# Two shared tiles at the end of a mixture of experts, three half slots at its head, and scans over two slots

## The chip, the core and the metric

One core of a Trainium2 chip runs the whole program. Its engines work side by side and are ordered by semaphores alone: TensorE (PE, with its weight loads PEld), VectorE (DVE), ScalarE (ACT), GpSimd (POOL) and SyncE (SP, which only issues transfers here). The metric is the device time in microseconds, as the median of several runs.

## What is computed

Two layers on 1024 tokens (4 sequences of 256) of 256 features, in float32. Each layer is x + s · silu(ffn), on normalised rows. The first is latent attention with 16 heads times a second attention of 16 small heads. The second is a recurrence times a mixture of 8 experts, top 1, with a shared expert for all tokens. The change touches the second, and the loads and order around it:

```python
# recurrence, over time (axis 1), feature axis cumsum
k = x @ W_z.T + b_z
log_z, log_coeffs = -softplus(-k), -softplus(k)
log_values = concat([log_h0, log_z + g_log(x @ W_h.T + b_h)], axis=1)
a_star = pad(cumsum(log_coeffs, axis=-1))
log_h = a_star + cumlogsumexp(log_values - a_star, axis=1)
log_h = (log_h - log_h.mean()) / std(log_h, ddof=1)      # over everything
s = layernorm(exp(log_h)[:, 1:] + x)
# mixture
gate = sigmoid(max(x @ router_w.T)); e = argmax(x @ router_w.T)
ffn = silu_mul((x*gate) @ w_gate_up[e]) @ w_down[e] + silu_mul(x @ shared_gate_up) @ shared_down
```

## The kernel before, in words

**Attention (0 to 285 us).** It is all written out in an order per engine. SyncE's list loads w_z and w_h when the first attention's last turns are done, and experts 0 and 1 when the second's results are back (line 370).

**Between (285 to 309).** For four pairs of tiles VectorE finishes the first layer and normalises, TensorE turns the tiles (`turned`), ScalarE copies them to xnT. TensorE makes eight products of the recurrence (`recurrent_inputs(0..7)`, 128 x 512, two matmuls in four passes each, in banks KH) and the router's (`router`). VectorE (718 to 761) makes from them the winners, each token's rank among its expert's (a product of ones and a triangle, s_rank), the positions pos_i, and the experts of the blocks, eid_i. GpSimd multiplies each tile by its gate (`gated`) and scatters the eight tiles to sorted_rows in DRAM. Rows are sorted by expert, in blocks of 64. SyncE loads the shared expert and six others.

**The slots (from 309).** M = 20 slots follow, one list per engine, m = 0 to 19. A slot is one 128-row unit of work for the experts:
- slots 0 to 2 (`halves`): the lower 64 rows of tiles 0 to 5, two tiles at a time, shared expert;
- slot 3: the whole of tile 7, shared expert;
- slots 4 to 18 (A0 = 4, LASTB = 18, `is_block`): block k = m - 4, 64 sorted rows for one expert, and in the other half of the array the upper 64 rows of tile k with the shared expert (k up to 5), or a block of expert k - 7's own rows (k from 7);
- slot 19: the whole of tile 6.

In slot m TensorE does gate_up(m) (a gate half and an up half), down(m - 2), the turning of a coming block's rows (`rows_in`), turn_inner(m - 1) and `piece(m)`. ScalarE does silu of the gate (`gate(m)`), the copy of the block's turned rows (rope_feat in the trace), from slot 5 on the copy of the turned inner rows of m - 1 (before that VectorE does it), and its piece. VectorE does the product with silu (`inner_rows`, L769), the row numbers, the copy of down's result (`out_rows(m - 2)`, which gives s_acc) and its piece. Down(m) waits for s_acc m, as there is one bank for results. GpSimd scatters the block's results to token_rows in DRAM (L1061). SyncE loads the next block when its buffer is free.

The recurrence is cut into pieces that ride along, placed by CUM, SCAN, SUM, MEAN, SQUARE and BACK: the cumulative sum over features on TensorE (slots 4 to 7), maxima scans on VectorE (6 and 8), Exp on ScalarE and eight scans on VectorE (slot 9), Ln and the sum (10), the mean with a ones product (11), Square (12) and its ones product (13), the last Exp (14), four turnings back (15 to 18) and layernorm. Every engine's list is in order: an instruction that waits holds all behind it.

**The end.** When all blocks are scattered, SyncE gathers token_rows in four pieces. For each entry of LAST VectorE adds the gathered rows (`with_routed`, or `last_rows` for the tile in the last bank), ScalarE does silu, and VectorE multiplies and adds (`result`); one entry (BESIDE) is GpSimd's. SyncE writes out.

The experts' eight weights lie in EXP, which the attention uses too: expert 7's part holds keys and latent rows of the first attention.

Of the kernel before, what the change touches and what calls it, by code (L numbers as in the profile page):

```python
# [5 lines left out]
P = 128  # L6
NB, S, D = 4, 256, 256
# [49 lines left out]
def recurrent_kernel(nc, a, out, debug=None):  # L57
# [8 lines left out]
    with ctx:  # L66
# [287 lines left out]
        halves = lambda m: (2 * m, 2 * m + 1) if m < A0 - 1 else None  # L354
        tile_of = lambda m: 7 if m == A0 - 1 else 6
# [11 lines left out]
        def _(sp_):  # L367
# [70 lines left out]
            order = (0, 1, 2, 6, 7, 3, 4, 5)  # L438
# [31 lines left out]
            for n, (t, w) in enumerate(LAST):  # L470
                if n == BESIDE:
                    eng.wait_ge(sem("s_final_beside"), 1)
                else:
                    eng.wait_ge(sem("s_final"), n + (n < BESIDE))
                eng.dma_start(o_v[:, t:t + w, :], routed[:, t:t + w, :]).then_inc(sem("s_out"), 16)
# [4 lines left out]
        def _(dve):  # L480
# [345 lines left out]
            def piece(m):  # L826
# [19 lines left out]
                if m == SCAN:  # L846
                    dve.wait_ge(sem("s_scan_exp"), 1)
                    for f in range(DK):
                        for b in range(NB):
                            last = nc.vector.tensor_tensor_scan(steps4(kraw)[:, f, b, :], steps4(kpos)[:, f, b, :],  # L850
                                                                steps4(hseq)[:, f, b, :], 0.0, op0=ALU.mult, op1=ALU.add)
                    last.then_inc(sem("s_scan"), 1)
# [5 lines left out]
                if m == MEAN:  # L858
                    tell(tsc(small[:, 11, 0:1], ps[:, BD, D:D + 1], -1.0 / N, None, ALU.mult), "s_mean")
                if m == SQUARE:  # L860
                    tsc(small[:, 13, :], ps[:, BD, D:D + 1].broadcast_to([P, NT]), 1.0 / (N - 1), None, ALU.mult).then_inc(sem("s_varh"), 1)
                    dve.wait_ge(sem("s_rstd"), 9)
                    tell(tt(small[:, 15, 0:1], small[:, 14, 0:1], small[:, 11, 0:1], ALU.mult), "s_hscale")
                if BACK < m <= BACK + 4:
                    normed(m - BACK - 1)

            def early_piece(m):

                if BACK < m <= BACK + 4:
                    k = m - BACK - 1  # L870
                    dve.wait_ge(sem("s_hback"), k + 1)
                    tell(tt(x2[:, 2 * k:2 * k + 2, :], ps[:, B7, :].rearrange("p (t c) -> p t c", t=2), xn[:, 2 * k:2 * k + 2, :],
                            ALU.add), "s_hback_used")
                    variance(k, x2)
# [12 lines left out]
            early_piece(M - 1)  # L887
            out_rows(M - 2)
            piece(M - 1)
# [7 lines left out]
            def last_rows(t):  # L897
                dve.wait_ge(sem("s_down"), M)
                dve.wait_ge(sem(f"s_gathered{t // 2}"), 16)
                tt(y[:, t, :], ps[:, down_bank(M - 1), 0:D], routed[:, t, :], ALU.add).then_inc(sem("s_acc"), 1)  # L900
# [916 lines left out]
```

## Time and profile before

| | us |
|---|---|
| median of 3 runs | 466.57 (466.51 to 467.35) |
| the profiled execution | 466.43 |
| its span | 464.6 |
| TensorE busy (matmuls) | 431.3 (93%) |
| VectorE busy | 317.3 (68%) |
| ScalarE busy | 264.5 (57%) |
| GpSimd busy | 199.4 (43%) |

Times in the rows are microseconds from the span's start, each row is start and length; L and a number is the line. Matmuls of TensorE overlap, so the cost of a group is from its start to the next one's. What stands in brackets is how long the engine was idle before it, and who ended that. A float32 matmul is shown as several. The chain is followed back from the last instruction; "issue" is time in which nothing shown was waited for.

### The profile page before, as it was taken

Reading aid. Unit: us, or ns where it says so; the run is one execution under the profiler, and the core shown is the slowest. Engines: PE = TensorE matmul, PEld = TensorE weight load, DVE = VectorE, ACT = ScalarE, POOL = GpSimd, SP = SyncE. Lnnn points to the kernel's source line nnn. Section 1 sums busy time; section 2 is a strip of 40 time slices with the busy share of each in tenths; the row PEclk is TensorE's granted clock in tenths of the full one; section 3 lists DMA queues with packets and bytes.
Section 4 is the critical chain, followed back from the end, with each engine's and each line's share of the span. In section 5 each row is a group of like instructions: output and inputs, shape, how many; then the busy total and the mean of one; then the engine's idle time right before and its main releaser. Section 6 shows DMA issues by size and latency. Waiting matters only on the chain.

```text
span 464.6 us, 8569 instructions
## 1 busy us (share of the span) xinstructions
PE 431.3 (93%) x2620; PEld 272.2 (59%) x2620; DVE 317.3 (68%) x1054; ACT 264.5 (57%) x670; POOL 199.4 (43%) x277
## 2 busy tenths in 40 slices
PE   4999999999999999999999999999899996998981
PEld 2765556666766766767777878644344443444540
DVE  6299786767777778788998858575635467216647
ACT  2634536576676677788787753469822284462212
POOL 2078448678787767731111001066211582132222
PEclk9999999999999999999999999999999997999996
DMA  8891251737846110010000007899000100110024
GB/s 271 216 272 40 47 162 39 107 70 90 115 78 78 40 45 3 1 47 2 2 2 2 1 1 273 320 387 355 25 11 13 35 19 24 28 45 24 13 80 136
DMA packets 34572, 40.89 MB, mean 88 GB/s; under 512 B 9904, under 2 KB 28656, under 8 KB 34016
## 3 DMA queue, kind: packets, MB, share of 16 engines
q1 hardware_dynamic: 33392, 37.72, 31.6%
q0 software_dynamic: 992, 2.56, 1.6%
q8 instruction: 22, 0.36, 0.3%
q14 instruction: 22, 0.18, 0.1%
q10 hardware_dynamic: 144, 0.07, 0.0%
HBM read 26.76 MB, written 5.19 MB: 69 GB/s over the span
## 4 chain that ended last, share of the span: by engine, by line
PE 72%; DVE 9%; ACT 7%; issue 5%; POOL 3%; DMA 3%; SPq 1%; DVEq 0%; ACTq 0%; POOLq 0%
PE ps L1690 10%; PE ps L239 7%; PE ps L1561 6%; PE ps L232 6%; PE ps L1709 6%; PE ps L1328 5%; PE ps L231 4%; PE ps L1400 4%; PE ps L1451 4%; PE ps L1585 3%; PE ps L1364 3%; PE ps L1341 2%; PE ps L1498 2%; ACT MB L283 2%; PE ps L1358 2%
## 5 line engine op out<-in xcount | busy, mean ns | idle before, releaser
L273 POOL TENSOR_SCALAR MB<-MB,ri 128x128 f32<-128x128 f32 (+1 forms) x128 | 69.1, 554 | 33.5 <-DVE ri L265 33.0
L283 ACT ACTIVATE MB<-MB,mx 128x128 f32<-128x128 f32 (+1 forms) x128 | 57.1, 447 | 45.7 <-DVE mx L250 45.6
L283 ACT ACTIVATE R<-R,mx 128x128 f32<-128x128 f32 (+1 forms) x128 | 50.6, 446 | 12.2 <-DVE mx L250 11.9
L1690 PE MATMUL ps<-EXP,rope_feat 128*64 (+1 forms) x184 | 54.8, 598 | 2.0 <-DVE MB L769 1.4
L250 DVE CUSTOM_DVE_ANT_0 MB<-ps,tables 128x128 f32<-128x128 f32 (+1 forms) x128 | 40.4, 353 | 23.4 <-PE ps L232 23.0
L769 DVE TENSOR_TENSOR MB<-MB,ps 128x512 f32<-128x512 f32 x20 | 13.8, 688 | 47.4 <-ACT MB L1305 41.2
L250 DVE CUSTOM_DVE_ANT_0 R<-ps,tables 128x128 f32<-128x128 f32 (+1 forms) x128 | 40.3, 354 | 7.8 <-PE ps L232 7.5
L259 DVE COPY EXP<-ps 128x384 f32<-128x384 f32 x80 | 43.7, 548 | 1.8 <-PE ps L239 1.8
L1690 PE MATMUL ps<-SH,xnT 128*64 128x512 f32 (+1 forms) x112 | 40.1, 598 | 0.0
L1061 POOL DMA_INDIRECT token_rows<-MB,row_i x15 | 17.0, 1135 | 52.2 <-DVE MB L794 28.4
L1400 PE MATMUL ps<-EXP,y 128*128 128x512 f32 x64 | 33.3, 602 | 3.2 <-ACT xnT L1127 1.7
L1305 ACT ACTIVATE MB<-ps 128x512 f32<-128x512 f32 x20 | 11.9, 598 | 40.6 <-PE ps L1690 40.4
L1709 PE MATMUL ps<-EXP,MB 128*64 (+1 forms) x184 | 30.3, 391 | 4.9 <-DVE y L796 4.6
L1690 PEld LDWEIGHTS ps<-EXP,rope_feat 128*64 128x64 f32 x184 | 15.6, 136 | 32.5 <-issue 32.4
L1561 PE MATMUL ps<-SH,EXP 128*128 128x256 f32 x128 | 34.1, 382 | 0.0
L239 PE MATMUL ps<-ident,MB 128*128 128x128 f32 x192 | 31.7, 274 | 1.8 <-POOL MB L273 1.8
L239 PE MATMUL ps<-ident,R 128*128 128x128 f32 x192 | 31.4, 273 | 0.3 <-DVE EXP L259 0.3
L979 POOL CAST QS<-EXP 128x256 fp32r (+1 forms) x32 | 12.0, 403 | 44.2 <-PE ps L232 44.2
L950 POOL TENSOR_TENSOR R<-R,rope_feat 128x512 f32<-128x512 f32 x16 | 24.8, 1551 | 12.0 <-DMA R<-R 12.0
L926 POOL TENSOR_TENSOR rstd<-ve,half_neg 128x2 f32<-128x2 f32 (+2 forms) x12 | 8.5, 710 | 49.9 <-DVE ve L500 42.7
L239 PEld LDWEIGHTS ps<-ident,MB 128*128 128x128 f32 x192 | 24.5, 141 | 9.0 <-POOL MB L273 3.4
L1709 PEld LDWEIGHTS ps<-EXP,MB 128*64 128x64 f32 x184 | 17.4, 141 | 20.6 <-issue 14.7
(268 smaller groups left out, 1037.2 us busy)
## 6 DMA issues: line engine op xcount, KB each, us to landing
EXP<-in_w_gu SPq DMA_DIRECT2D x8, 1024.0 KB, 13.3
R<-R SPq DMA_DIRECT2D x64, 64.0 KB, 2.0
EXP<-in_w_dn SPq DMA_DIRECT2D x8, 512.0 KB, 13.0
EXP<-in_w_nope SPq DMA_DIRECT2D x1, 2048.0 KB, 10.9
EXP<-in_w_o SPq DMA_DIRECT2D x1, 2048.0 KB, 12.9
EXP<-xn SPq DMA_DIRECT2D x16, 128.0 KB, 4.6
EXP<-EXP SPq DMA_DIRECT2D x16, 128.0 KB, 4.9
sorted_rows<-EXP SPq DMA_DIRECT2D x1, 1536.0 KB, 7.5
```

The lines of the kernel that those rows point to most:

```text
L232: nc.tensor.matmul(bank[:, P:WIDE], c.q_of(odd, j, 2 * b + 1), c.k_of(j, b, S), start=True, stop=True)\
L239: last = nc.tensor.transpose(ps[:, TB[l % 2], k * P:(k + 1) * P], c.prob[l % c.prob_depth][:, k * P:(k + 1) * P], ident[:, :])
L250: last = nc.vector.tensor_tensor_reduce(out=c.scr[l % c.scr_depth][:, lo:hi], in0=ps[:, c.banks[u % c.depth], lo:hi], in1=mask[:, lo:hi], ...
L259: nc.vector.tensor_copy(c.turned(l), ps[:, TB[l % 2], 0:WIDE]).then_inc(c.s_pt, 1)
L273: last = nc.gpsimd.tensor_scalar(v[:, lo:hi], v[:, lo:hi], ri[:, at, k + q:k + q + 1], 1.0, ALU.mult, ALU.mult)
L283: last = nc.scalar.activation(c.prob[l % c.prob_depth][:, lo:hi], c.scr[l % c.scr_depth][:, lo:hi], ACT.Exp, bias=c.least(l, q), scale=-1. ...
L950: tt(v, v, rope_feat[:, 0, :].unsqueeze(1).broadcast_to([P, 2, S]), ALU.mult).then_inc(sem("s_cosine"), 1)
L1328: tr = lambda o, i_, k=P: nc.tensor.transpose(o, i_, ident[0:k, 0:k])
L1400: mm_(ps[:, QB[h], :], wcat0[:, n, at:at + P], qaT0[:, h * 512:(h + 1) * 512], start=True, stop=False)
L1561: ins = mm_(ps[:, bank, q * D:(q + 1) * D], xcT[:, n, t:t + P], wo_abs[:, n, :], start=(n == 0), stop=(n == NP - 1))
L1690: last = mm_(ps[r, bank[m % 2], :], rows(m, r, k), weight(m, r, k * 2 * FF + w * FF, FF), start=(k == 0), stop=(k == 1))
L1709: last = mm_(ps[r, down_bank(m), 0:D], part(innT_sb[m % 2], k, r), weight(m, r, DK * 2 * FF + k * D, D), start=(k == 0), stop=(k == 3))
```

## The change

The whole of tile 7 moves from slot 3 to the end: A0 is 3, blocks are in slots 3 to 17, and tiles 6 and 7 in slots 18 and 19. All slots but the halves so begin one number sooner, M stays 20. The recurrence's constants change as shown, and VectorE's pieces of the scans, the sum and the residuals stand at the start of the slot (`head_piece`), four scans in slot 10 and four in 11. In slots 1 to 4 VectorE copies the turned inner rows before the product with silu. The router's products stand one `recurrent_inputs` sooner, ScalarE's `tilde(3)` later. GpSimd copies the token numbers before it waits for the gates, and does no result. Expert 7 is loaded once the first attention is done.

```diff
-        A0 = 4
-        M = A0 + NBLK + 1
-        LASTB = M - 2
+        A0 = 3
+        M = A0 + NBLK + 2
+        LASTB = M - 3
-        CUM, SCAN, SUM, MEAN, SQUARE, BACK = 4, 9, 10, 11, 13, 15
-        LAST = ((0, 2), (2, 2), (4, 2), (7, 1), (6, 1))
-        BESIDE = 1
+        CUM, SCAN, SUM, MEAN, SQUARE, BACK = 4, 10, 12, 12, 13, 15
+        LAST = ((0, 2), (2, 2), (4, 2), (6, 1), (7, 1))
-        halves = lambda m: (2 * m, 2 * m + 1) if m < A0 - 1 else None
-        tile_of = lambda m: 7 if m == A0 - 1 else 6
+        halves = lambda m: (2 * m, 2 * m + 1) if m < A0 else None
+        tile_of = lambda m: m - LASTB + 5
...
-            order = (0, 1, 2, 6, 7, 3, 4, 5)
+            order = (0, 1, 2, 6, 3, 4, 5)
+            eng.wait_ge(mla.s_av, NP * NB)
+            weights(EXP[:, (E - 1) * FX:E * FX], a["w_gu"][E - 1], a["w_dn"][E - 1], "s_wexp")
...
+            def head_piece(m):
+                if m in (SCAN, SCAN + 1):
+                    f = m - SCAN
                     dve.wait_ge(sem("s_scan_exp"), 1)
-                    for f in range(DK):
-                        for b in range(NB):
+                    for b in range(NB):
...
+                if m == BACK + 1:
+                    residual(0)
+                if m == BACK + 2:
+                    residual(2)
...
-            for m in range(M - 1):
-                early_piece(m)
+            for m in range(LASTB + 1):
+                head_piece(m)
+                if 1 <= m <= EARLY:
+                    if m >= 2:
+                        out_rows(m - 2)
+                    inner_turned(m - 1)
                 inner_rows(m)
-                for k in blocks_in(m):
-                    row_numbers(k)
-                if m >= 2:
+                if m == BACK + 1:
+                    residual(1)
+                if m >= A0:
+                    for k in blocks_in(m):
+                        row_numbers(k)
+                if m > EARLY:
                     out_rows(m - 2)
-                if 1 <= m <= EARLY:
-                    inner_turned(m - 1)
                 piece(m)
-            out_rows(M - 3)
-            early_piece(M - 1)
-            out_rows(M - 2)
-            piece(M - 1)
+                if m == A0 - 1:
+                    for k in blocks_in(m):
+                        row_numbers(k)
+            residual(3)
+            out_rows(LASTB - 1)
+            normed(2)
+            out_rows(LASTB)
+            normed(3)
+            inner_rows(M - 2)
             inner_rows(M - 1)
...
-            dve.wait_ge(sem("s_acc"), M - 1)
+            dve.wait_ge(sem("s_acc"), M - 2)
             for t, tiles in LAST[0:3]:
                 with_routed(t, tiles)
+            last_rows(M - 2)
             result(0)
-            with_routed(7, 1)
-            last_rows(6)
+            result(1)
+            last_rows(M - 1)
             for n in range(2, 5):
                 result(n)
...
+            pool.wait_ge(sem("s_spr"), 4)
+            for t in range(NT):
+                nc.gpsimd.tensor_copy(gated_rows[t][:, D:RW], tokens[:, t:t + 1])
...
-            t, tiles = LAST[BESIDE]
-            v = slice(t, t + tiles)
-            pool.wait_ge(sem("s_g1"), BESIDE + 1)
-            tt(y[:, v, :], s1[:, v, :], y[:, v, :], ALU.mult).then_inc(sem("s_pool_chain"), 1)
...
-            turned_rows("s_xT1", "s_xnT1", range(6))
+            turned_rows("s_xT1", "s_xnT1")
...
             A(small[:, 18, :], small[:, 16, :], ACT.Exp, scale=-1.0).then_inc(sem("s_gate_exp"), 1)
+            tilde(3)
...
-                if m == SCAN:
+                if m == SCAN - 1:
                     act.wait_ge(sem("s_scan_in"), 1)
                     A(hseq, hseq, ACT.Exp)
...
                 if m == SCAN + 1:
-                    act.wait_ge(sem("s_scan"), 1)
+                    act.wait_ge(sem("s_scan"), 2)
                     A(kraw, kraw, ACT.Ln).then_inc(sem("s_scan_ln"), 1)
...
             recurrent_inputs(0)
-            recurrent_inputs(1)
             turned(4)
             turned(5)
-            recurrent_inputs(2)
             router((2, 3))
+            recurrent_inputs(1)
             turned(6)
             turned(7)
-            recurrent_inputs(3)
+            recurrent_inputs(2)
             pe.wait_ge(sem("s_xnT1"), NT)
             router((4, 5, 6, 7))
+            recurrent_inputs(3)
             recurrent_inputs(4)
-            recurrent_inputs(5)
...
+            recurrent_inputs(5)
             recurrent_inputs(6)
             recurrent_inputs(7)
...
+                if BACK <= m:
+                    turned_back((0, 2, 3)[m - BACK])
...
                 gate_up(m)
+                if m == BACK + 1:
+                    turned_back(1)
                 if m >= 2:
                     down(m - 2)
...
-            down(M - 3)
+            down(LASTB - 1)
+            turn_inner(LASTB)
+            gate_up(M - 2, ((0, BG),))
+            down(LASTB)
+            gate_up(M - 2, ((1, BU),))
+            gate_up(M - 1, ((0, BG),))
             turn_inner(M - 2)
-            gate_up(M - 1, ((0, BG),))
+            gate_up(M - 1, ((1, BU),))
             down(M - 2)
-            gate_up(M - 1, ((1, BU),))
             turn_inner(M - 1)
             down(M - 1)
```

The ones products stay in `piece(MEAN)` and `piece(SQUARE)` of TensorE, Square in `piece(MEAN + 1)` of ScalarE.

## Rows read from the trace of the kernel before

**Rows 1.** The page, part 4: chain that ended last, shares by engine
```profile
PE 72%; DVE 9%; ACT 7%; issue 5%; POOL 3%; DMA 3%; SPq 1%; DVEq 0%; ACTq 0%; POOLq 0%
```

**Rows 2.** Waits of TensorE, 280 to 466: us in total, times, longest
```profile
PE ps L1709 <- DVE y L796: 4.6, 1, 4.6
```

**Rows 3.** Chain, in order of time, 440 to 466: start, length, what
```profile
446.12 0.44 DVE MB L794
...
447.31 2.45 DMA token_rows<-MB,row_i
...
451.06 3.59 DMA R<-token_rows
...
462.06 0.43 DVE R L907
```

**Rows 4.** TensorE's timeline, 440 to 466: start, length, instruction, idle before
```profile
449.45 0.66 PE L1328 MATMUL ps<-ident,MB 128*128 128x128 f32 x4 [1.47 <-DVE MB L769]
450.79 3.66 PE L1709 MATMUL ps<-SH,MB 128*128 128x256 f32 x8 [0.69 <-ACT MB L1253]
```

**Rows 5.** VectorE's timeline, 450 to 466
```profile
455.47 1.64 DVE L906 TENSOR_TENSOR y<-R,y 128x512 f32<-128x512 f32 x1
...
459.49 0.68 DVE L906 TENSOR_TENSOR y<-R,y 128x512 f32<-128x512 f32 x1
```

**Rows 6.** Chain, 374 to 394
```profile
377.57 4.60 POOL R L1049
...
382.65 4.17 DVE R L850 x7
...
388.61 3.68 PE ps L1709 x16
```

**Rows 7.** VectorE's timeline, 374 to 400
```profile
380.05 6.77 DVE L850 TENSOR_TENSOR_SCAN R<-R 128x257 f32<-128x257 f32 x8 [4.15 <-ACT R L1286]
```

**Rows 8.** TensorE's timeline, head of the slots, 316 to 333
```profile
319.97 1.90 PE L1709 MATMUL ps<-SH,MB 128*64 128x256 f32 x16
...
331.13 0.64 PE L1690 MATMUL ps<-EXP,rope_feat 128*64 x1 [1.38 <-DVE MB L769]
```

**Rows 9.** ScalarE's timeline, head of the slots, 316 to 334
```profile
323.90 0.60 ACT L1305 ACTIVATE MB<-ps 128x512 f32<-128x512 f32 x1
...
329.53 0.66 ACT L1259 ACTIVATE rope_feat<-ps 128x256 f32<-128x256 f32 x2
```

**Rows 10.** TensorE's timeline, slot 13, at full clock
```profile
399.58 3.65 PE L1690 MATMUL ps<-EXP,rope_feat 128*64 x16
403.06 1.90 PE L1709 MATMUL ps<-EXP,MB 128*64 x16
404.89 0.87 PE L1328 MATMUL ps<-ident,MB 128*128 128x128 f32 x6
```

**Rows 11.** ScalarE's timeline, 396 to 410
```profile
399.68 0.60 ACT L1253 ACTIVATE MB<-ps 128x512 f32<-128x512 f32 x1
400.18 2.00 ACT L1292 ACTIVATE R<-R,small 128x2056 f32<-128x2056 f32 x1
```

**Rows 12.** Timeline of all engines, 301 to 326
```profile
301.35 0.23 DVE L718 COPY MB<-ps 128x64 f32<-128x64 f32 x1 [4.01 <-PE ps L1592]
...
320.00 0.96 POOL L1022 DMA_INDIRECT sorted_rows<-MB,pos_i  x1 [0.31 <-issue]
...
325.25 1.13 SPq L460 DMA_DIRECT2D MB<-sorted_rows  x2
```

**Rows 13.** DMA queues: GB/s per 1/40 of the span; count, KB, median us to landing
```profile
GB/s 271 216 272 40 47 162 39 107 70 90 115 78 78 40 45 3 1 47 2 2 2 2 1 1 273 320 387 355 25 11 13 35 19 24 28 45 24 13 80 136
...
MB<-sorted_rows SPq DMA_DIRECT2D x23, 64.2 KB, 2.2
...
token_rows<-MB,row_i POOLq DMA_INDIRECT x15, 2.6
```

**Rows 14.** Stretch of half a microsecond: length, PE busy, granted clock, DMA
```profile
386.50:387.00 0.50, 0.00 (x0) 0.50 0.00 0
```

More of the change, by code:

```diff
@@ L845, in piece @@
                     tt(hseq, hseq, hmin, ALU.subtract).then_inc(sem("s_scan_in"), 1)
-                if m == SCAN:
+                if m == MEAN:
+                    tell(tsc(small[:, 11, 0:1], ps[:, BD, D:D + 1], -1.0 / N, None, ALU.mult), "s_mean")
+                if m == SQUARE:
+                    tsc(small[:, 13, :], ps[:, BD, D:D + 1].broadcast_to([P, NT]), 1.0 / (N - 1), None, ALU.mult).then_inc(sem("s_varh"), 1)
+                    dve.wait_ge(sem("s_rstd"), 9)
+                    tell(tt(small[:, 15, 0:1], small[:, 14, 0:1], small[:, 11, 0:1], ALU.mult), "s_hscale")
+                if BACK < m:
+                    normed(m - BACK - 1)
+            def head_piece(m):
+                if m in (SCAN, SCAN + 1):
+                    f = m - SCAN
                     dve.wait_ge(sem("s_scan_exp"), 1)
-                    for f in range(DK):
-                        for b in range(NB):
-                            last = nc.vector.tensor_tensor_scan(steps4(kraw)[:, f, b, :], steps4(kpos)[:, f, b, :],
-                                                                steps4(hseq)[:, f, b, :], 0.0, op0=ALU.mult, op1=ALU.add)
+                    for b in range(NB):
+                        last = nc.vector.tensor_tensor_scan(steps4(kraw)[:, f, b, :], steps4(kpos)[:, f, b, :],
+                                                            steps4(hseq)[:, f, b, :], 0.0, op0=ALU.mult, op1=ALU.add)
                     last.then_inc(sem("s_scan"), 1)
@@ new lines, in head_piece, with residual @@
+                if m == BACK + 2:
+                    residual(2)
+            def residual(k):
+                dve.wait_ge(sem("s_hback"), k + 1)
+                tell(tt(x2[:, 2 * k:2 * k + 2, :], ps[:, B7, :].rearrange("p (t c) -> p t c", t=2), xn[:, 2 * k:2 * k + 2, :],
+                        ALU.add), "s_hback_used")
+                variance(k, x2)
+            for m in range(LASTB + 1):
[4 more added lines that the diff above has]
+                    inner_turned(m - 1)
+                inner_rows(m)
+                if m == BACK + 1:
[4 more added lines that the diff above has]
+                if m > EARLY:
@@ L895, in with_routed, with last_rows @@
                 tell(tt(y[:, v, :], y[:, v, :], routed[:, v, :], ALU.add), "s_ffn")
-            def last_rows(t):
-                dve.wait_ge(sem("s_down"), M)
+            def last_rows(m):
+                t = tile_of(m)
+                dve.wait_ge(sem("s_down"), m + 1)
                 dve.wait_ge(sem(f"s_gathered{t // 2}"), 16)
-                tt(y[:, t, :], ps[:, down_bank(M - 1), 0:D], routed[:, t, :], ALU.add).then_inc(sem("s_acc"), 1)
+                tt(y[:, t, :], ps[:, down_bank(m), 0:D], routed[:, t, :], ALU.add).then_inc(sem("s_acc"), 1)
             def result(n):
@@ L1062, in rows_out @@
                                              in_=ob[k % OB][0:r, 0:D], in_offset=None).then_inc(sem(f"s_ob{k % OB}"), 16)
-            for m in range(M - 1):
+            for m in range(LASTB + 1):
                 piece(m)
@@ L1235, in _ @@
             tilde(2)
-            turned_rows("s_xT1", "s_xnT1", (6, 7))
-            tilde(3)
             act.wait_ge(sem("s_k_sb"), 2)
@@ L1305, in gate @@
                 A(act_sb[m % 2], ps[:, BG[m % 2], :], ACT.Silu).then_inc(sem("s_silu"), 1)
-            for m in range(M - 1):
+            for m in range(LASTB + 1):
                 gate(m)
@@ L1313, in _ @@
                 piece(m)
+            inner_turned(LASTB)
+            gate(M - 2)
             inner_turned(M - 2)
@@ L1757, in _ @@
                 gate_up(m)
+                if m == BACK + 1:
+                    turned_back(1)
                 if m >= 2:
```

59 lines of the change are left out of this document (19 added, 40 removed).

## The prediction

> **What bounds the kernel now.** First the chain that ended last [rows 1]: nearly three quarters of the span is TensorE. So a microsecond counts where it makes TensorE idle or slow, or lies behind its last product. TensorE's own waits [rows 2] and the tail [rows 3 to 5] then give the places, and three stand out.
>
> The end: the last block's down product ends at 446.1 (call it X). Its rows are copied out, scattered, and gathered only once that has landed (447.3 to 449.8, then 451.1 to 454.65); VectorE ends at 462.5, which is X + 16.4 [rows 3]. Meanwhile TensorE has one tile left, waits 1.47 and 0.69, and does its last product at half pace, 3.66 us [rows 4].
>
> The scans: TensorE stands for 4.6 us [rows 2] ahead of down(9) in slot 11. It needs s_acc 9, which VectorE gives in slot 10, behind eight scans [rows 6, 7].
>
> The head: ScalarE loads tables between silus and recurrent pieces. Block 0 begins at 331.13 after a wait of 1.38 [rows 8], 1.2 behind the end of ScalarE's copy of its turned rows at 329.9 [rows 9].
>
> Either way there are 20 slots. By their starts one takes 3.5 for gate_up, 1.8 for down, 0.9 for turns: 6.2 us, some 6.0 without rows to turn [rows 10].
>
> **Part 1, two tiles at the end.** One slot moves from ahead of X to behind it, so X comes 6.1 earlier (between 6.0 and 6.2). Behind the new X stand, by [rows 4, 10]: an up half 1.8, a gate half 1.75, turns 0.6, an up half 1.7, down 1.9, turns 0.6, ScalarE's copy 0.7, down 1.9: TensorE ends at X + 11.1. The last rows' scatter and the gathers come as now, at X + 6.7 to 8.6, under this work. VectorE has, from X + 7.2, three additions of 0.73, one tile's addition 0.44, two results of 1.4, the last tile's addition 0.44, and the last three results 3.0 (now 459.5 to 462.5 [rows 5]): it ends at X + 16.2. So VectorE's own queue sets the end, and TensorE's last product is done some 1.6 before VectorE asks for it. Together 6.1 + 0.2: **-6.3**. GpSimd no longer does one of the results. Each of the two 512-wide products of the first result took 1.64 beside GpSimd's, later ones 0.68 [rows 5]: a pair falls from 3.3 to 1.4, which pays for the pair that VectorE takes over. If all stayed at 1.64, it would cost 3.8 more: the upper bound, far from the row without a neighbour.
>
> **Part 2, scans over two slots.** The Exps stay in slot 9 (SCAN was 9, they are now in SCAN - 1 = 9). Four scans stand at the start of slot 10, where all eight stood in effect. Eight took 6.77 [rows 7]; half is 3.4, and VectorE would be free at 383.4. But the chain has seven in 4.17 (0.6 each) from 382.65 on, right behind GpSimd's 4.6 us subtraction, which ends at 382.2 [rows 6]. So the first, begun at 380.05, took 2.6, and four take 2.6 + 1.8: until 384.45. The Trainium skill (SBUF — State Buffer, § Who interferes with whom) states that a VectorE instruction with two SBUF inputs and a GpSimd instruction that reads SBUF exclude each other, the second waiting for the whole of the first. By that rule, the trace agrees, halving the scans halves only what is behind GpSimd; by the mean of eight the sum would be 1.0 lower. What follows the scans until down(9) takes 1.8 (386.82 to 388.61 [rows 6]): down(9) at 386.2. TensorE is done at 384.03, so it idles 2.2 instead of 4.6. Today the place costs 6.85: from 384.03 to the end of the turns at 393.4 are 9.4 for 2.55 of work, since down ran at half pace (3.68 [rows 6]). Cost after 2.2 to 2.4, gain **-4.5** before any loss of clock (-4.0 to -5.5). The other four scans, 386.1 to 388.5, end in time for out_rows(9) at 390.2, ahead of down(10) at 392.5: hidden, with 2 us over. Ln goes to slot 11 of ScalarE (done 392.7, table included), the sum to slot 12 of VectorE (2.3, done 395.1), and TensorE's ones product of slot 12 is due at 395.05: **+0.1** (0 to 1).
>
> **Part 3, a new wait.** MEAN is now 12, SQUARE still 13. ScalarE's Square stands in its piece(MEAN + 1) = 13, behind its copy of the turned inner rows 12. TensorE makes these directly ahead of its own piece(13), which waits for s_sumsqh. Today Square runs a slot earlier (400.18 [rows 11]). After the change TensorE stands for the copy 0.6, Square 2.0 [rows 11] and its sum 0.2: 2.85. Behind the waiting product the whole next block is queued; its expert's number is read only then, between 0 and the 1.2 of the head, I take 0.5 because most of these 1.2 would lie under the ones product. **+3.4** (2.6 to 4.0). out_rows(11), varh and GpSimd's root move with it; Exp of slot 14 keeps its distance to TensorE. Parts 2 and 3 together: -1.0.
>
> **Part 4, the head.** Block 0 stands in slot 3, so its rows are asked for in slot 2, where TensorE ends down(0) at 321.8 [rows 8]. Two chains meet. The rows: VectorE waits 4.0 for the router's products today [rows 12]; they come one pair of recurrent products (1.8) sooner. k_rows(4), now bound by its own products, leaves 1.2 of this for s_pos (0 to 1.8); GpSimd's token copies run in its idle time, and its gating has ended by then. The last scatter starts at 318.8, not 320.0. It took 5.2 to SP's release at 325.25 [rows 12]; token_rows takes 2.6 when the queues are quiet [rows 13]. One expert fewer is 1.5 MB, 4 us at 387 GB/s [rows 13], so the queues are empty at about 320.5. Landed: 321.9 (321.4 to 324.0), the loads 2.2 later [rows 13]: 324.1. The other chain is ScalarE: silu(2) comes at 323.9 [rows 9] behind the same pieces as now, and its copy of the turned rows can't end before 324.9, with rows or without. Then 1.2 until the first product: block 0 at **326.0**. Its slot, the next one and the upper product end at 339.5, which is where 338.4 stands now (gate_up(5)): **+1.1** (0.9 to 3.3).
>
> The same skill (DMA: Bandwidth & Descriptors, § Anatomy of one DMA — SWDGE (gpsimd) path) puts such a DMA at 2.0 us plus its bytes at 436 GB/s; for 131 KB that is an estimate of 2.3, landed at 321.1, while the trace under load has 5.2. As ScalarE's chain holds, the sum by it stays, and only late rows would be less likely.
>
> **Edits at nothing.** Expert 7's load stands behind w_z and w_h on SP, where the queues carry 1 to 2 GB/s [rows 13] and SP has nothing behind it until expert 0; its cover is the whole attention. inner_turned ahead of inner_rows frees down(1), but h(2) now waits for turn(1): 326.8, asked for at 331. tilde(3) ends some 0.1 ahead of the rank product that needs it; missed, it costs 0.2. The four turnings back are the same four, their bank free in time: 0 to 0.4.
>
> **Clock.** The granted clock fell to 0.50, the level of 1.2 GHz, while TensorE stood for the 4.6 us [rows 14], and again behind the two waits of 2.16 together at the tail [rows 4]; it did not fall for 1.38 in the head [rows 8]. On one down it cost 1.8 [rows 4, 6, 10]. After the change there are three gaps: in the head 2.25 and smaller pieces, 3.0 in all; 2.2 at the scans; 3.4 at the Square. I price a fall at 1.4 (0.9 to 1.8, as part of it lies in the gap) and take two of three: **+2.8** (0 to 5.4).
>
> **Sum.** Span 464.6 - 6.3 - 1.0 + 1.1 + 2.8 = 461.2. The profiled execution took 466.43, 1.83 over its span and 0.14 under the median: 463.0.
>
> **Rivals.** (a) The clock holds or falls once: 460.2 to 461.6. For it speaks the 1.38, against it the 2.16. (b) Square is no wait: 463.0 - 3.4 - 1.4 = 458.2. Against it: ScalarE's queue is in order, and the copy ahead of Square needs TensorE's turn. (c) The clock falls three times, or once for longer: 464.4 to 465.5. (d) Slower: the rows of block 0 land no sooner than now. With SP's release at 325.2 and the loads at 327.4, block 0 starts at 329.3, and the time is 466.3; with one more fall of the clock 467.7. It decides from a start at 329.6 on. For it: scatter and weights share the engines at full load, and TensorE asks for the rows 7 us sooner than now. Against: 4 us less of weights, and a start 1.2 earlier.
>
> **Chances.** Forecast 0.50 (its own range 461.7 to 464.4), (a) 0.19, (b) 0.07, (c) 0.12, (d) 0.12, of which half lies within the band. A measurement of this kernel can tell 0.2% from no change, 0.9 us: faster is under 465.6, slower over 467.5. So faster 0.87, same 0.07, slower 0.06. The range 459.8 to 466.0 leaves out (b), the end of (c) and most of (d), and holds the rest with the bounds of part 4 that don't add up to late rows.
>
> **What would show it.** Right: block 0 near 326 with ScalarE's copy just ahead of it; down(9) held some 2.2 us behind the scans, the first of them 2.6 long; a wait of TensorE near 2.9 ahead of the second ones product, released by ScalarE's Square; X near 443; TensorE done at X + 11, VectorE at X + 16.2, with no wait for a gather over 0.5. Wrong: no wait at the Square, VectorE's results at 1.6 with GpSimd quiet, or rows landing after 325.

## The result, and the profile after

| | before | changed |
|---|---|---|
| median of 18 runs each, us | 467.81 (466.43 to 469.5) | 465.26 (464.24 to 466.58) |
| the profiled execution | 466.43 | 465.78 |
| its span | 464.6 | 463.6 |
| TensorE busy | 431.3 | 432.7 |

The ratio is 0.9949 [0.9936, 0.9962]: 2.4 us faster (1.8 to 3.0), where 3.6 had been forecast, and the time is 2.3 over the forecast of 463.0. The gain is sure and a third smaller than predicted. Ratios leave out executions in the chip's slower state, which here are three of the twelve of one kernel, the one with block 0's rows turned behind the inner rows.

In the page of the changed kernel, part 4, the chain's shares answer to [rows 1]; below it stands the row of the granted clock from part 2, in 40 slices of 11.6 us:

```profile
PE 72%; DVE 8%; ACT 5%; issue 5%; DMA 5%; POOL 3%; SPq 1%; DVEq 0%; POOLq 0%; ACTq 0%
...
PEclk9999999999999999999999999999899998989997
```

ScalarE's share fell by two points and DMA's rose by two: in the head the chain now follows the rows, which come last by a little. Counted from 0, the 8 of slice 28 is the head, those of slices 33 and 35 are the scans and the Square. TensorE's waits from 280 to 466 (total, times, longest) answer to [rows 2]:

```profile
PE ps L1750 <- ACT R L1302: 2.7, 1, 2.7
PE ps L1340 <- DMA MB<-sorted_rows: 2.5, 2, 2.1
PE ps L1721 <- DVE y L794: 2.3, 1, 2.3
```

The wait behind the scans (the third row) went from 4.6 to 2.3; the first two rows are new. Then three stretches of the changed kernel, one behind each of these waits (from:to, length, TensorE, weight loads, VectorE, ScalarE and GpSimd busy, granted clock, DMA share, GB/s):

```profile
325.80:329.00 3.20, 3.20 (x12) 1.49 (x12) 1.40 (x4) 2.98 (x3) 2.75 (x1) 0.51 0.00 0
390.50:393.60 3.10, 3.10 (x11) 1.49 (x11) 1.82 (x5) 1.08 (x3) 0.79 (x2) 0.50 0.15 38
410.95:414.25 3.30, 3.30 (x10) 1.01 (x8) 0.16 (x1) 0.00 (x0) 1.64 (x2) 0.50 0.11 40
```

In each, TensorE is busy all the time at the level of 1.2 GHz, half of its 2.4. Half of the 9.6 us, 4.8, is the most that these stretches can cost, where nothing else holds TensorE; compared stage by stage below, the three falls cost 3.8. The kernel before had one such stretch at its scans [rows 14], at 0.50 from 386.1 to 392.5 with TensorE busy for 3.9 of it, and a second on its last product [rows 4], which the changed kernel runs in 1.99 instead of 3.66.

This is one execution. The mean granted clock is 0.983 to 0.985 in thirteen of the eighteen and 0.989 or 0.990 in five, so the falls are not the same in all of them. Which of them were missing in the five no trace shows, and the mean also counts the tail, where TensorE is done.

### The profile page after: what moved, and what is told of

Same layout as the page of the kernel before. It is cut to its first block, busy times and chain, and to the rows that moved or that the text cites. A ratio compares the mean times of both kernels' runs of the same rounds, so it can differ in the third digit from the quotient of the medians.

```text
span 463.6 us, 8568 instructions
## 1 busy us (share of the span) xinstructions
PE 432.7 (93%) x2620; PEld 272.2 (59%) x2620; DVE 315.1 (68%) x1055; ACT 264.2 (57%) x670; POOL 194.3 (42%) x275
## 4 chain that ended last, share of the span: by engine, by line
PE 72%; DVE 8%; ACT 5%; issue 5%; DMA 5%; POOL 3%; SPq 1%; DVEq 0%; POOLq 0%; ACTq 0%
PE ps L1702 10%; PE ps L239 7%; PE ps L1573 6%; PE ps L232 6%; PE ps L1340 6%; PE ps L1721 6%; PE ps L231 4%; PE ps L1412 4%; PE ps L1463 4%; PE ps L1376 3%; PE ps L1353 2%; PE ps L1510 2%; PE ps L1597 2%; POOL sorted_rows L1037 2%; ACT MB L283 2%
## 5 line engine op out<-in xcount | busy, mean ns | idle before, releaser
L1702 PE MATMUL ps<-EXP,rope_feat 128*64 (+1 forms) x184 | 57.9, 631 | 1.1 <-issue 0.7
L767 DVE TENSOR_TENSOR MB<-MB,ps 128x512 f32<-128x512 f32 x20 | 13.7, 686 | 40.9 <-ACT MB L1315 34.6
L1702 PE MATMUL ps<-SH,xnT 128*64 128x512 f32 (+1 forms) x112 | 41.1, 607 | 0.0
L1079 POOL DMA_INDIRECT token_rows<-MB,row_i x15 | 15.5, 1030 | 52.9 <-DVE y L794 26.1
L1702 PEld LDWEIGHTS ps<-EXP,rope_feat 128*64 128x64 f32 x184 | 16.5, 144 | 34.0 <-issue 34.0
L1721 PE MATMUL ps<-EXP,MB 128*64 (+1 forms) x184 | 29.0, 383 | 2.6 <-DVE y L794 2.3
L1721 PEld LDWEIGHTS ps<-EXP,MB 128*64 128x64 f32 x184 | 16.7, 137 | 17.4 <-issue 11.1
## 6 DMA issues: line engine op xcount, KB each, us to landing
EXP<-in_w_dn SPq DMA_DIRECT2D x8, 512.0 KB, 11.1
EXP<-in_w_nope SPq DMA_DIRECT2D x1, 2048.0 KB, 11.6
```

Of the source, the lines that this page charges most:

```text
L1702: last = mm_(ps[r, bank[m % 2], :], rows(m, r, k), weight(m, r, k * 2 * FF + w * FF, FF), start=(k == 0), stop=(k == 1))
L1721: last = mm_(ps[r, down_bank(m), 0:D], part(innT_sb[m % 2], k, r), weight(m, r, DK * 2 * FF + k * D, D), start=(k == 0), stop=(k == 3))
```

## Where the time went, stage by stage

Each row compares a stage's length in the two traces; "forecast" is the sum of the terms that fall in it, falls of the clock left out.

| stage | forecast | measured | difference |
|---|---|---|---|
| all ahead of the slots, unchanged (seen at the load of w_z) | 0 | +0.7 | +0.7 |
| up to gate_up(5) | +1.1 | +2.3 | +1.2 |
| up to the end of slot 11's turns | -4.5 | -3.5 | +1.0 |
| up to the end of the second ones product | +3.0 | +3.9 | +0.9 |
| up to the end of the last block (X) | -5.6 | -4.4 | +1.2 |
| from X on | -0.2 | +0.1 | +0.3 |

The 0.5 that the forecast gives to the expert's number stands in the fifth row, since TensorE stood for it behind the ones product. X is taken as the start of TensorE's next group, 446.00 before and 444.94 now.

**The head.** The changed kernel's chain, 318 to 331 (start, length, what):

```profile
319.55 3.12 DMA sorted_rows<-MB,pos_i
...
323.33 2.12 DMA MB<-sorted_rows
325.45 0.04 issue
325.50 1.50 PE ps L1340 x6
327.00 4.14 PE ps L1702 x13
```

The last scatter landed 3.1 us after its issue, not the 5.2 of [rows 12], and the last load took 2.1 (2.2 in [rows 13]). So the rows landed at 325.45. The other chain is there at the same time, as ScalarE's timeline of the changed kernel shows:

```profile
324.74 0.60 ACT L1315 ACTIVATE MB<-ps 128x512 f32<-128x512 f32 x1
325.23 0.38 ACT L1269 ACTIVATE rope_feat<-ps 128x256 f32<-128x256 f32 x1
325.99 0.38 ACT L1269 ACTIVATE rope_feat<-ps 128x256 f32<-128x256 f32 x1 [0.38 <-PE ps L1340]
```

Block 0 starts 2.26 behind this silu(2) (324.74 to 327.00); it can't be much sooner, as the kernels below show (2.1 in the three that don't wait for the second turning). With the fall, block 0's slot and the next take 14.4 (326.9 to 341.3) against 13.4 in the last kernel below, whose clock holds: 1.0 for the fall. Here the page of the Trainium skill that the prediction weighed (DMA: Bandwidth & Descriptors, § Anatomy of one DMA — SWDGE (gpsimd) path), 2.3 as an estimate for such a scatter, is still under what is measured with emptier queues, 3.12.

**The scans.** VectorE's timeline from 380 to 392, the changed kernel, with the idle time ahead in brackets; behind it GpSimd's subtraction from the same kernel's timeline:

```profile
382.76 4.47 DVE L858 TENSOR_TENSOR_SCAN R<-R 128x257 f32<-128x257 f32 x4 [4.10 <-ACT R L1296]
...
388.35 0.43 DVE L794 COPY y<-ps 64x256 f32<-64x256 f32 x1
388.81 2.44 DVE L858 TENSOR_TENSOR_SCAN R<-R 128x257 f32<-128x257 f32 x4
```

```profile
380.35 4.57 POOL L1064 TENSOR_TENSOR R<-R 128x2056 f32<-128x2056 f32 x1
```

Four scans take 4.47 beside GpSimd, and four of the same size take 2.44 alone. GpSimd is done at 384.92, and the chain goes on from the first scan at 385.40. So that scan lasted 2.6 from its start at 382.76, as [rows 6, 7] had it: some 2.1 of waiting until GpSimd was done, and some 0.5 of its own.

Down(9) then starts in the changed kernel as the first line shows (TensorE's timeline). The second is the same product in the kernel below that gives GpSimd a result again, whose only edit is in the last 10 us; the third is that kernel's stretch behind the wait (columns as above):

```profile
389.02 2.35 PE L1721 MATMUL ps<-EXP,MB 128*64 x8 [2.27 <-DVE y L794]
```

```profile
390.18 1.94 PE L1730 MATMUL ps<-EXP,MB 128*64 x8 [2.28 <-DVE y L797]
```

```profile
390.50:393.60 3.10, 3.10 (x18) 1.75 (x18) 2.99 (x7) 1.00 (x3) 1.27 (x1) 1.00 0.24 63
```

The wait is the same, and there the clock held. From down(9) to the second ones product it is 19.8 us in the changed kernel (389.02 to 408.81) and 18.7 in that one (390.18 to 408.89): this fall cost 1.1.

**The sum.** Behind slot 11 VectorE makes the sum, then the product with silu of slot 12, and gate_up(13) waits for that product (VectorE's timeline, then TensorE's):

```profile
396.74 2.30 DVE L864 CUSTOM_DVE_ANT_0 R<-R 128x2056 f32<-128x2056 f32 x1 [4.39 <-ACT R L1299]
...
398.97 0.68 DVE L767 TENSOR_TENSOR MB<-MB,ps 128x512 f32<-128x512 f32 x1
```

```profile
399.95 1.51 PE L1702 MATMUL ps<-EXP,rope_feat 128*64 x6 [0.38 <-DVE MB L767]
```

From gate_up(12) to gate_up(13) are 7.2 us, and 6.3 would be so without waits (in the kernel before, 6.12 from one such start to the next, 393.46 to 399.58, and 0.2 for a ones product). It is the same 7.2 where the clock holds (392.86 to 400.04 in the kernel above), so some 0.8 of the 0.9 in the fourth row of the table is VectorE's queue. Where the clock held, the sum itself was done 8.9 behind the start of down(9), as forecast; the product behind it in the queue was not counted.

**The Square.** ScalarE's timeline and then TensorE's, from 405 to 416, of the changed kernel:

```profile
406.18 0.60 ACT L1263 ACTIVATE MB<-ps 128x512 f32<-128x512 f32 x1
406.67 2.00 ACT L1302 ACTIVATE R<-R,small 128x2056 f32<-128x2056 f32 x1
408.57 0.19 ACT L1302 ACTIVATION_READ_ACCUMULATOR R<-R,small 128x1 f32 x1
```

```profile
408.81 0.38 PE L1750 MATMUL ps<-small,ones 128*128 128x1 f32 x2 [2.67 <-ACT R L1302]
409.66 5.35 PE L1702 MATMUL ps<-EXP,rope_feat 128*64 x16 [0.47 <-issue]
```

Copy, Square and its sum stand ahead of the product as the forecast laid them out. The 0.47 behind it is what the forecast had for the expert's number; the profile names no engine for it (issue). The next gate_up takes 5.35 where [rows 10] has 3.65: 1.7 for this fall alone.

**The end.** X is 444.94. VectorE's timeline from 450:

```profile
453.51 0.69 DVE L906 TENSOR_TENSOR y<-y,R 128x512 f32<-128x512 f32 x1 [0.76 <-DMA R<-token_rows]
454.44 0.69 DVE L906 TENSOR_TENSOR y<-y,R 128x512 f32<-128x512 f32 x1 [0.25 <-DMA R<-token_rows]
...
455.51 0.68 DVE L918 TENSOR_TENSOR y<-R,y 128x512 f32<-128x512 f32 x1
...
461.07 0.42 DVE L919 TENSOR_TENSOR R<-y,x_res 128x256 f32<-128x256 f32 x1
```

VectorE ends at X + 16.5, and its results take 0.68 as forecast. The third piece of the gather landed at 454.35, X + 9.4 instead of X + 8.6. Outside the span, too, something changed: the time is 2.1 to 2.2 over the span in all eighteen executions, where the kernel before has 1.8 to 1.9. These 0.3 us no engine's row shows; among the kernels below, those that give GpSimd more instructions have 1.8 again, and why stays open.

## The experiments

Theory 1 is the sum of the prediction with rival (c) in its place for the clock: three gaps, each followed by some 3 us at half clock, add to what the gaps cost themselves. All medians are compared by their ratio to the kernel before, which was timed beside each; the changed kernel's is 0.9949.

### Square out of TensorE's way

The same kernel with ScalarE's Square ahead of the gate of slot 13, and so ahead of the copy that depends on TensorE's turn:

```diff
-                if m == MEAN + 1:
-                    act.wait_ge(sem("s_mean"), 1)
-                    A(hseq, kraw, ACT.Square, bias=small[:, 11, 0:1], accum_out=small[:, 12, 0:1]).then_inc(sem("s_sumsqh"), 1)
...
             for m in range(LASTB + 1):
+                if m == MEAN + 1:
+                    act.wait_ge(sem("s_mean"), 1)
+                    A(hseq, kraw, ACT.Square, bias=small[:, 11, 0:1], accum_out=small[:, 12, 0:1]).then_inc(sem("s_sumsqh"), 1)
                 gate(m)
```

> Changed kernel, with ScalarE's Square moved from behind the copy of the turned inner rows of slot 13 to ahead of its silu of slot 13 (it is ready at 400.2 and ScalarE idles until 403.65). Theory 1, the Square is a wait of its own on TensorE: the 2.67 us ahead of the second ones product and the 0.47 behind it go, and with them the fall of the clock that made gate_up(14) take 5.35 instead of 3.5. About 4.5 under the changed kernel: near 460.7, ratio to before 0.985. Rival, the wait only hides another (the next block's rows or the last Exp): TensorE stands elsewhere in slots 13 to 15, and the time falls by under 1: 464.5.

Measured: 459.86 us, 0.9842 [0.9815, 0.987], 1.1% or 5.0 us below the changed kernel. TensorE has no wait for the Square. So the change, in placing the Square there, gave up twice what it gained in all: 2.7 of wait, 0.5 behind the ones product, 1.7 of clock. The two profiled spans differ by more, 6.5, because this execution also began 0.3 sooner and had no fall at its scans.

### The same wait, filled with products

To part the wait from the clock, the wait stays, and TensorE does eleven products that nobody reads while it lasts:

```diff
                 if m == SQUARE:
+                    for q in range(11):
+                        mm_(ps[:, BD, 384:512], ident[:, :], xnT[:, 0, 0:P], start=True, stop=True)
                     pe.wait_ge(sem("s_sumsqh"), 1)
```

> Changed kernel, with eleven products of 128 x 128 into unused columns of the result bank issued by TensorE in the gap ahead of the second ones product (some 2.6 us of work, whose results nobody reads). The wait stays where it is, only its idle time is filled. Theory 1, the clock's fall is a cost apart from the idle time: gate_up(14) takes 3.5 again, the ones product starts near 408.8 of the changed kernel's time, 1.5 to 1.9 under the changed kernel: 463.5. Rival, the idle time is all there is: no change (465.3), or later by what the products overrun.

Measured: 462.44 us, 0.9886 [0.9859, 0.9913], 2.9 us below the changed kernel. TensorE's timeline of this kernel, 404 to 414:

```profile
405.31 2.62 PE L1750 MATMUL ps<-xnT,ident 128*128 128x128 f32 x22
408.15 0.38 PE L1752 MATMUL ps<-small,ones 128*128 128x1 f32 x2 [0.22 <-ACT R L1302]
409.00 3.65 PE L1702 MATMUL ps<-EXP,rope_feat 128*64 x16 [0.47 <-issue]
```

From the ones product to VectorE's copy of the last block are 34.6 us here (408.15 to 442.75) and 36.3 in the changed kernel (408.81 to 445.11), with the same work between: 1.7 us is what this fall cost, within theory 1's 1.5 to 1.9. More work made the kernel faster: with the idle time filled, the clock did not fall there. The rest of the 2.9 is not shown to be the filling's: in the profiled spans (460.9 for 463.6) the other 1.1 is a fall at the scans that this execution did not have, ahead of the edit and behind the same wait of 2.27.

### Scans in one slot again

```diff
-                if m in (SCAN, SCAN + 1):
-                    f = m - SCAN
+                if m == SCAN:
                     dve.wait_ge(sem("s_scan_exp"), 1)
-                    for b in range(NB):
-                        last = nc.vector.tensor_tensor_scan(...)
-                    last.then_inc(sem("s_scan"), 1)
+                    for f in range(DK):
+                        for b in range(NB):
+                            last = nc.vector.tensor_tensor_scan(...)
+                    last.then_inc(sem("s_scan"), 2)
```

> Changed kernel, with all eight scans at the head of slot 10 again. Theory 1, splitting pays only what lies behind GpSimd's subtraction, four scans of 0.6: down(9) is held 4.7 instead of 2.3, 2.4 more, and the clock is at half for longer, 0 to 1.5 more: 467.7 to 469. The sum comes a little sooner, which gives back at most 0.4. Rival, the split gave nothing since the other half, the sum and the mean became the bound: under 0.5 more, 465.5.

Measured: 469.02 us, 1.0035 [1.0019, 1.0051]. Splitting the scans is worth 0.86%, 4.0 us; undone, the whole change is a loss. The wait itself accounts for 2.35 of that. The fall behind the Square was also longer in the profiled execution (the next gate_up 6.3 from start to start, 5.2 in the changed kernel), though nothing was edited there. TensorE's waits of this kernel show the old stop again:

```profile
PE ps L1721 <- DVE y L794: 4.6, 1, 4.6
```

### GpSimd's subtraction in two halves

The other cause of the scans' length is the subtraction behind which the first one stands. It is cut in two, and the first half is done in slot 7:

```diff
-                    dve.wait_ge(sem("s_mxa"), 1)
+                    dve.wait_ge(sem("s_mxa"), 2)
...
-                if m == CUM + 6:
-                    tt(e1, hmin, e1, ALU.subtract).then_inc(sem("s_mxa"), 1)
+                if m in (CUM + 3, CUM + 6):
+                    h = slice(0, HW // 2) if m == CUM + 3 else slice(HW // 2, HW)
+                    if m == CUM + 3:
+                        pool.wait_ge(sem("s_maxima"), 1)
+                        pool.wait_ge(sem("s_mk"), 2)
+                    tt(e1[:, h], hmin[:, h], e1[:, h], ALU.subtract).then_inc(sem("s_mxa"), 1)
```

> Changed kernel, with GpSimd's subtraction behind the maxima (4.57 us in slot 10) cut in two halves: the first, whose inputs are ready in slot 6, done in slot 7, the second in slot 10. Theory 1, the first scan of slot 10 waits for GpSimd's subtraction (it took some 2.7 where the next three took 0.6 each): with GpSimd done at 382.7, as the scans begin, four take 2.4, down(9) is held some 0.3 instead of 2.3, and the clock doesn't fall behind it: 2.0 and 0 to 1.5 under the changed kernel, 462. Rival, the first scan is long for a reason of its own (the Exp just ahead, a first use): no change, 465.3.

Measured: 462.41 us, 0.9901 [0.9868, 0.9933]. VectorE's timeline of this kernel:

```profile
383.26 2.45 DVE L858 TENSOR_TENSOR_SCAN R<-R 128x257 f32<-128x257 f32 x4 [4.10 <-ACT R L1300]
```

The first four scans now take what the second four do, and TensorE waits 0.2 where it waited 2.3. The edit touches GpSimd's instruction alone, and its second half ends at 383.22, just ahead of the scans: so it was this instruction that had held VectorE's, as the Trainium skill's rule in the prediction has it (SBUF — State Buffer, § Who interferes with whom); 2.6 for one scan beside it and 0.6 without it agree with that rule.

### Expert 7 loaded with the others

```diff
-            order = (0, 1, 2, 6, 3, 4, 5)
-            eng.wait_ge(mla.s_av, NP * NB)
-            weights(EXP[:, (E - 1) * FX:E * FX], a["w_gu"][E - 1], a["w_dn"][E - 1], "s_wexp")
+            order = (0, 1, 2, 6, 7, 3, 4, 5)
```

> Changed kernel, with expert 7's load back in its old place behind expert 6. Theory 1, the queues' load sets when the scatter lands: the last scatter takes 5.2 instead of 3.1, the rows land 2.1 later, block 0 starts 2.1 later, TensorE's wait in slot 2 grows from 2.1 to 4.2: 467.4 or, with a longer fall of the clock, 468. Rival, ScalarE's copy of the turned rows is the bound in the head anyway (its silu of slot 2 ends at 325.2, the rows are there at 324.85), so up to 0.5 more only: 465.7.

Measured: 467.41 us, 1.0002 [0.9987, 1.0017]: the whole gain is gone. This is rival (d) of the prediction, made real. The release of the rows' load (SyncE's timeline) stands at the figure of [rows 12], partly by chance, since this execution began its slots 1.0 later (309.89 for 308.88); TensorE waits for it:

```profile
325.25 1.13 SPq L459 DMA_DIRECT2D MB<-sorted_rows  x2
```

```profile
327.39 0.47 PE L1338 MATMUL ps<-ident,MB 64*128 64x64 f32 x2 [4.51 <-DMA MB<-sorted_rows]
```

Block 0 starts at 329.52, 2.5 later than in the changed kernel.

The other way round, the kernel before with this one edit (the same three lines the other way):

> The kernel before with one edit: expert 7 is loaded once the first attention is done, as in the change. Theory 1: in the kernel before block 0's start is set by ScalarE's chain, with the rows in hand (TensorE turned them ahead of it), so 4 us less of weights on the queues change nothing: 0.999 to 1.001, and no new idle time in the attention, where the loads are hidden. Rival: the attention's transfers or the memory ports feel 1.5 MB more, 0.3 to 1 us slower; or the rows' landing did bind, 1 us faster.

Measured: 468.4 us, 1.0015 [0.9997, 1.0033], no difference. The last scatter lands sooner here too, 2.7 us after its start (322.38 to 325.05) instead of 5.2, but from the first gate_up to block 0 it is 22.25 us with and without the edit. Moving the load of expert 7 is worth nothing by itself and 0.5% with the head that asks for the rows a slot earlier.

### Block 0's rows turned behind the inner rows

```diff
+                if m == A0 - 1:
+                    turn_inner(m - 1)
                 for k in blocks_in(m):
                     rows_in(k)
-                if m >= 1:
+                if m >= 1 and m != A0 - 1:
                     turn_inner(m - 1)
```

> Changed kernel, with TensorE's turning of the inner rows 1 ahead of the turning of block 0's and 1's rows in slot 2, so that it fills 0.6 of the gap. Theory 1, the head is bound by rows, ScalarE's copy and 1.2 to 1.4 from there to the first product, and the turning lay under that: 0.2 less idle time, and at most a fall of the clock less often: 0 to 0.8 under, 465.0. Rival, TensorE's own work in that slot is the bound: 0.6 to 1.2 under at half clock, 464.2.

Measured: 465.9 us, 0.9958 [0.9929, 0.9987], no difference from the changed kernel that can be told. Its twelve runs lie between 461.98 and 469.97, far wider than any other kernel's here. The spread goes with the mean granted clock: 0.994 in the shortest, 0.977 in the four longest (468.63 to 469.97). Why it varies so much in this kernel stays open. The order breaks the wait in two (1.4 and 1.2). In its profiled execution block 0 starts at 326.39, 2.1 behind silu(2) at 324.30, where the changed kernel has 2.26: what binds there is ScalarE's chain, and 0.2 us is all that the order could give.

### GpSimd does one result again

```diff
-            result(1)
...
+            t, tiles = LAST[1]
+            v = slice(t, t + tiles)
+            pool.wait_ge(sem("s_g1"), 2)
+            tt(y[:, v, :], s1[:, v, :], y[:, v, :], ALU.mult).then_inc(sem("s_pool_chain"), 1)
+            pool.wait_ge(sem("s_pool_chain"), 2)
+            tt(routed[:, v, :], y[:, v, :], x_res[:, v, :], ALU.add).then_inc(sem("s_final_beside"), 1)
```

> Changed kernel, with the second result (tiles 2 and 3) computed by GpSimd again. Theory 1, VectorE and GpSimd exclude each other on instructions with two inputs in the shared memory: the first result's two instructions take 1.64 instead of 0.69 each (1.9 more), VectorE is spared 1.4: 0.3 to 0.7 over, 465.8. Rival, they run side by side once both have begun: 1.4 under, 463.9.

Measured: 465.38 us, 0.996 [0.9941, 0.9978], the same as without. VectorE's timeline and GpSimd's, 455 to 460:

```profile
456.33 1.57 DVE L921 TENSOR_TENSOR y<-R,y 128x512 f32<-128x512 f32 x1
457.94 1.63 DVE L922 TENSOR_TENSOR R<-y,x_res 128x512 f32<-128x512 f32 x1
```

```profile
456.08 1.27 POOL L1095 TENSOR_TENSOR y<-R,y 128x512 f32<-128x512 f32 x1 [7.46 <-ACT y L1343]
457.43 1.59 POOL L1097 TENSOR_TENSOR R<-y,x_res 128x512 f32<-128x512 f32 x1
```

VectorE's pair takes 3.2 beside GpSimd's and 1.4 alone, so GpSimd takes one pair (1.4) off the queue and makes another 1.8 longer: 0.4 more. The spans show it (median 463.55, and 463.1 for the changed kernel), and the time outside the span, 1.8 here instead of 2.1 to 2.2, takes it back.

### Together

All three edits (Square early, subtraction halved, block 0's rows turned behind the inner rows):

> Changed kernel with three edits together: Square ahead of ScalarE's silu of slot 13, the subtraction in two halves, the turning of inner rows 1 first in slot 2. Theory 1, the two stalls are in series and independent: 5.4 (measured for the Square), 3.5 (2.0 of wait and a fall) and 0.3 add up: near 456.1, ratio 0.976. Rival, with the scans early something else holds slot 11 or 12 (the Ln or the sum): the sum of the parts isn't reached, 458 or more.

Measured: 457.65 us, 0.9796 [0.9766, 0.9826]. Without the third edit:

> The changed kernel with Square ahead of ScalarE's gate of slot 13 and GpSimd's subtraction in two halves (slots 7 and 10), block 0's turn as in the change. Theory 1: the Square's wait and the scans' wait are worth what they were alone (0.9842 and 0.9901 against 0.9949 of the changed kernel), together 1.6% below it: 0.979 of the kernel before, 458. The turn of block 0's rows behind turn_inner adds nothing to that. Rival: the combination of three (0.9796) owed about 1 us to the turn order, and two alone give 0.982 or more.

Measured: 457.1 us, 0.9791 [0.9759, 0.9822]. The third edit adds nothing; the other two give together what they give alone (1.1% and 0.5%). Then, with nine products in the head's gap:

```diff
                 if m >= 2:
                     down(m - 2)
+                if m == A0 - 1:
+                    pe.wait_ge(sem("s_hT_sb"), A0 - 2)
+                    for q in range(9):
+                        mm_(ps[:, rows_bank(0), 384:512], ident[:, :], xnT[:, 0, 0:P], start=True, stop=True)
                 for k in blocks_in(m):
                     rows_in(k)
```

> As the one before, with nine 128x128 products that nobody reads put on TensorE in the head, where it waits for block 0's rows (about 2.1 us idle, now some 0.2). Theory 1: the clock fell in the head because of that idle time, and its loss there is the longer turning and the longer gate_up (4.58 for 3.65): with the products the clock holds, block 0's gate_up takes 3.7, and the time is 1.0 to 1.5 us lower than the one before: 456.8, 0.976. Rival: ScalarE's silu and copies set block 0's start, and the products only sit in the way of the rows' turning: no gain, or a loss of up to 0.5.

Measured: 455.48 us, 0.9753 [0.9723, 0.9783], the fastest here and 2.5% under the kernel before. Three stretches of it, as above:

```profile
320.00:330.00 10.00, 9.24 (x66) 5.45 (x62) 4.53 (x7) 9.85 (x10) 4.54 (x1) 1.00 0.13 41
380.00:394.00 14.00, 13.61 (x79) 6.20 (x75) 9.85 (x18) 10.46 (x14) 2.89 (x3) 1.00 0.12 29
405.00:414.00 9.00, 8.47 (x59) 4.30 (x56) 1.67 (x4) 7.40 (x10) 0.96 (x1) 1.00 0.09 31
```

The clock is full in all three places, and block 0 starts 2.1 behind silu(2). The intervals of the last two kernels overlap, so the filling is shown by the stretch (1.00 for 0.51) rather than by the medians, which differ by 1.6. In the two traces the stage from the first gate_up to gate_up(5) shrinks by 1.2 (31.8 to 30.5); another 0.6 of the spans' difference arose ahead of the slots.

## Why the prediction was off

**The step that failed is the clock's**: "I price a fall at 1.4 and take two of three: +2.8". In the profiled execution all three gaps were followed by a stretch at 0.50, and by the stages these cost 1.0 in the head, 1.1 at the scans and 1.7 at the Square: 3.8 for 2.8. The mechanism was right and its size was not. The single price of 1.4 does not hold either, and neither does a fixed count, as the traces of the kernels below show. Each row has the wait ahead of down(9), whether the clock fell behind it, and the gate_up behind the Square's wait of 2.67, from its start to the next group's (3.48 at full clock):

| kernel | wait at the scans | fall behind it | gate_up behind the Square |
|---|---|---|---|
| changed | 2.27 | yes | 5.17 |
| Square out of the way | 2.28 | no | no wait |
| Square's wait filled | 2.27 | no | 3.48 |
| expert 7 with the others | 2.29 | no | 4.92 |
| block 0's rows behind the inner rows | 2.28 | no | 4.81 |
| GpSimd does one result | 2.28 | no | 6.47 |
| subtraction in two halves | 0.25 | no | 5.17 |
| scans in one slot | 4.62 | yes | 6.31 |

So the same wait at the scans was followed by a fall in one trace of six, and the same wait at the Square in all six that have it unfilled, at 1.3 to 3.0 us. Taking two of three was not a bad count; what the range of one price (0.9 to 1.8) missed is that a fall behind the same gap can last twice as long. What decides this is not shown here. The median lies in the band of rival (c), which had 0.12, but partly for other reasons than (c) gives, as follows.

**The rest of the gap to the span** (463.6 for 461.2, 2.4): 1.0 from the clock; 0.7 arose ahead of anything that the change touches (the load of w_z stands at 201.25 in this execution, 200.59 in that of before, and between 200.3 and 202.4 in the others); 0.8 at gate_up(13), which waited for VectorE's product behind the sum, a wait that the forecast did not have; 0.3 from X on, where the gather landed 0.8 later than taken; 0.2 more in the head; and, the other way, 0.5 less than forecast between the second ones product and X, not traced further. The figures are rounded and add up to 2.5.

**From the span to the median.** The forecast took 1.83 outside the span, and it is 2.18 (0.35 more). The profiled execution stands 0.52 over its median, where the forecast had it 0.14 under. The forecast's last sum also comes to 463.17 and not 463.0 (461.2 + 1.83 + 0.14).

**The base.** The execution profiled before, 466.43, turned out the lowest of 18 with a median of 467.81. The sum against it was right in form, but a median of three runs had hidden that. The forecast difference of 3.6 us stands against 2.4 measured; the absolute time is 2.3 off.

**What held.** Part 1: TensorE ended at X + 10.7 (11.1, though its terms add up to 10.95), VectorE at X + 16.5 (16.2), and it is VectorE's queue that sets the end; the kernel with GpSimd's result shows that the end hardly depends on who does it. Part 2: the first scan 2.6, TensorE's wait 2.3 (2.2). Part 3: a wait of 2.67 and 0.47 (2.85 and 0.5), the best-sized term and the costliest oversight of the change: the Square alone was worth 5.0 us. Part 4: block 0 at 327.0; less the 0.7 from ahead that is 326.3 (326.0), with the two chains meeting as laid out, and the last scatter landed at 322.7, so 322.0 (321.9). The 4 us of weights that leave the queues are what keeps the rows from being late.

Rival (b) had 0.07 and needed an edit to come true; (a) did not occur; (d) was one edit away.

## What to carry to other kernels

When a step is moved by a slot, look at what stands between it and its consumer in the in-order queue of its engine: one Square behind a copy that depended on TensorE cost as much as splitting the scans gained. Look also at what is queued behind an instruction that moves: the product behind the sum cost 0.8. Price a gap of TensorE twice, once for itself and once for a fall of the clock behind it, and give the fall a range rather than a price: behind gaps of 2.1 to 2.7 us it cost nothing in five traces of the same wait and up to 3.0 at another. Products without purpose in a gap that can't be closed are a cheap test of that, and here a gain. Take the base from more runs than three when the expected difference is under 1%.

## What was not expected of the hardware

A wait of TensorE of 2.3 us at the scans was followed by half clock in one trace of six and a wait of 2.67 at the Square in six of six; behind the latter the stretch at 0.50 lasted 3.3 us in the changed kernel and 6.7 (409.0 to 415.7) in the one with GpSimd's result, with the same instructions around it. Eleven products that nobody reads saved 1.7 us in the stage behind them. The same w_z load, ahead of all that was changed, stood anywhere from 200.3 to 202.4 in thirteen executions, so a difference of 1 us between two single profiles says nothing until their unchanged parts are compared. The landing of the last scatter changed from 5.2 to 3.1 us when 1.5 MB of weights had left the queues, and was 5.5 with them back (319.71 to 325.25).
